# Window attention followed by a dynamic depthwise convolution: the order of the work within a slot

**Profiler page.** How to read it: one execution, slowest core, us unless ns; L and a number is a source line. 1 busy time by engine, 2 the same in 40 slices (tenths; PEclk the granted TensorE clock), 3 DMA queues, 4 the chain that set the end, 5 groups by cost and what they waited for, 6 DMA issues and landing times.

```text
span 1737.6 us, 49278 instructions
## 1 busy us (share of the span) xinstructions
PE 1484.7 (85%) x19664; PEld 1057.8 (61%) x19664; DVE 1311.8 (75%) x2393; ACT 1075.8 (62%) x1734; POOL 1047.6 (60%) x850
## 2 busy tenths in 40 slices
PE   0099999994989999996798999999498999999776
PEld 0057776773566767775465777767356777777545
DVE  2369999994468999996456999998446888988634
ACT  0057788762457777784365777776145778777334
POOL 1038888882027888886004888888202789888600
PEclk9999999997999999998898999999699999999888
DMA  4312223322451322223543222322254121111165
GB/s 126 104 33 62 56 55 88 74 67 55 105 164 45 97 60 60 56 58 80 105 117 117 62 56 57 97 64 67 59 109 152 40 56 38 37 38 38 32 129 170
DMA packets 97341, 134.07 MB, mean 77 GB/s; under 512 B 18664, under 2 KB 68040, under 8 KB 97096
## 3 DMA queue, kind: packets, MB, share of 16 engines
q1 hardware_dynamic: 92104, 105.78, 23.4%
q10 hardware_dynamic: 5120, 26.74, 6.9%
HBM read 78.07 MB, written 27.70 MB: 61 GB/s over the span
## 4 chain that ended last, share of the span: by engine, by line
PE 50%; DVE 16%; POOL 11%; issue 10%; DMA 5%; SPq 3%; ACT 2%; POOLq 0%; DVEq 0%; ACTq 0%
PE ps_t L916 7%; PE ps_s L903 6%; PE ps_s L1008 5%; POOL area L355 5%; PE ps_o L929 5%; PE ps_qk L886 5%; DVE area L689 4%; PE ps_vy L938 4%; PE ps_vy L939 4%; PE ps_qk L882 3%; PE ps_vy L892 3%; DVE sm L698 3%; DMA chunk<-in_x 3%; PE ps_t L945 2%; POOL area L369 2%
## 5 line engine op out<-in xcount | busy, mean ns | idle before, releaser
L355 POOL TENSOR_TENSOR area<-area,mx 128x768 f32<-128x768 f32 x256 | 376.8, 1472 | 282.0 <-DVE mx L694 282.0
L360 POOL TENSOR_TENSOR area<-area,rc 128x768 f32<-128x768 f32 x256 | 376.5, 1471 | 52.9 <-DVE rc L702 52.8
L457 ACT ACTIVATE area<-area 128x768 f32<-128x768 f32 x256 | 215.8, 843 | 187.6 <-POOL area L355 186.8
L689 DVE TENSOR_TENSOR area<-ps_s,bias 128x768 f32<-128x768 f32 x256 | 244.9, 957 | 96.1 <-PE ps_s L903 90.1
L694 DVE TENSOR_REDUCE mx<-area 128x12 f32<-128x768 f32 x256 | 244.0, 953 | 8.9
L698 DVE TENSOR_REDUCE sm<-area 128x12 f32<-128x768 f32 x256 | 242.5, 947 | 3.8
L461 ACT ACTIVATE area<-ps_t 128x768 f32<-128x768 f32 x256 | 203.2, 794 | 43.1 <-PE ps_t L916 43.0
L916 PE MATMUL ps_t<-idn,area 128*128 128x128 f32 x1536 | 225.6, 284 | 0.8
L938 PEld LDWEIGHTS ps_vy<-wp,area 96*128 96x128 f32 x1024 | 163.0, 194 | 75.7 <-issue 60.9
L938 PE MATMUL ps_vy<-wp,area 96*128 96x96 f32 x1024 | 200.5, 278 | 8.2 <-DVE v L710 4.9
L929 PEld LDWEIGHTS ps_o<-area,v 128*32 128x32 f32 x6144 | 125.5, 110 | 134.2 <-ACT area L461 101.7
(11 more groups left out here) (131 smaller groups left out, 2098.6 us busy)
## 6 DMA issues: line engine op xcount, KB each, us to landing
x<-x ACTq DMA_DIRECT2D x64, 408.0 KB, 7.4
chunk<-in_x SPq DMA_DIRECT2D x128, 192.0 KB, 2.6
area<-toep SPq DMA_DIRECT2D x192, 128.0 KB, 3.3
out<-x SPq DMA_DIRECT2D x60, 384.0 KB, 4.9
slab<-in_x SPq DMA_DIRECT2D x32, 576.0 KB, 4.3
slab<-in_x SPq DMA_DIRECT2D x32, 192.0 KB, 4.7
kk<-in_w SPq DMA_DIRECT2D x4, 441.0 KB, 3.7
out<-area SPq DMA_DIRECT2D x4, 384.0 KB, 4.1
```

The lines of the kernel that those rows point to most:

```text
L355: nc.gpsimd.tensor_tensor(s[i % 4], s[i % 4], mx[i % 4][:].unsqueeze(2).broadcast_to([P, GH, N]), ALU.subtract).then_inc(s_sub, 1)
L360: nc.gpsimd.tensor_tensor(s[i % 4], s[i % 4], rc[i % 4][:].unsqueeze(2).broadcast_to([P, GH, N]), ALU.mult).then_inc(s_p, 1)
L457: nc.scalar.activation(s[i % 4], s[i % 4], ACT.Exp).then_inc(s_exp, 1)
L689: tt(s[i % 4].rearrange("p (e j a) k -> p e j (a k)", e=2, a=2), ps_s[:, :, 0:2 * P].rearrange("p j (e n) -> p e j n", e=2), term, ALU.add ...
```

**Timings so far.**

- time, median of 3 runs (lowest to highest): 1738.19 us (1733.88 to 1739.11)
- the profiled execution: its time, its span: 1739.37 us, 1737.6 us
- busy share of the span: TensorE, VectorE, ScalarE, GpSimd: 85%, 75%, 62%, 60%
- busy share from 640 to 720 us, in an attention stage: TensorE, VectorE, ScalarE, GpSimd: 96%, 94%, 78%, 89%
- granted TensorE clock from 640 to 720 us: 1.00 of full speed
- multiplication by the reciprocal (L360, GpSimd), mean of one: 1471 ns
- maximum (L694), sum (L698), reciprocal (L702) on VectorE, from 560 to 780 us, mean of one: 953, 948, 228 ns
- output's addition (L721 and, for the edge column, L725), from 560 to 780 us: 12.2 and 3.6 us in 24 units
- waits of TensorE's products from 560 to 780 us: 6.2 us: 3.5 for the output's addition, 2.7 for the evacuated transposes

**Computes.**

```python
xs = jnp.roll(gn(x), (-4, -4), axis=(2, 3))           # windows of 8x8 tokens, 6 heads of 16
q, k, v = qkv(xs)
attn = jnp.einsum('bhqd,bhkd->bhqk', q * SCALE, k) + bias + MASK
out = jnp.einsum('bhqk,bhkd->bhqd', softmax(attn), v)
x = x + roll(out @ proj_w.T + proj_b, (4, 4))
...
x = x + dynamic_depthwise_conv(gn(x))
```

**Change tried.** In each slot TensorE multiplied in the order transposes, scores, dense products (keys and projection, or values and queries), values; the scores now come behind the dense products. VectorE now takes the sum and the reciprocal first, then the work of the unit, and the addition of the bias and the maximum last. Sum, reciprocal and multiplication are done one slot ahead of the transposes instead of two; the subtraction two slots ahead instead of three. The exponential stays two slots ahead, but ScalarE takes it after the evacuation of the transposes (and of the keys, or after the squares).

```diff
--- before.py
+++ after.py
@@ -379,10 +379,10 @@
                         i = 2 * k + h
                         n = WG * b + 2 * KU * r + i
                         left = 2 * KU - 1 - i if last else AHEAD
-                        if left >= AHEAD:
-                            sub_max(i + AHEAD, n + AHEAD)
-                        if left >= AHEAD - 1:
-                            mult(i + AHEAD - 1, n + AHEAD - 1)
+                        if left >= 2:
+                            sub_max(i + 2, n + 2)
+                        if left >= 1:
+                            mult(i + 1, n + 1)
                         if h == 1 and not (first and k == 0):
                             sums(b, r if k > 0 else r - 1, (k - 1) % KU)
 
@@ -395,10 +395,9 @@
                     pool.wait_ge(s_cleared, 3 + b)
                 else:
                     pool.wait_ge(s_cleared, 3)
-                for i in range(AHEAD):
+                for i in range(2):
                     sub_max(i, WG * b + i)
-                for i in range(AHEAD - 1):
-                    mult(i, WG * b + i)
+                mult(0, WG * b)
                 row(b, 0, True, False)
                 with pool.Fori(1, ROWS - 1) as r:
                     row(b, r, False, False)
@@ -503,12 +502,13 @@
                             if first and k == 1:
                                 wait_past(act, s_out[0], 32 * b)
                             evac_ot(ua - 1, (k - 1) % 2)
-                        if not (last and i + AHEAD - 1 >= 2 * KU):
-                            exp(i + AHEAD - 1, n + AHEAD - 1)
                         evac_pt(n)
+                        more = not (last and i + 2 >= 2 * KU)
                         if h == 0:
                             if not (last and k >= 2):
                                 evac_k(ua + 2, k % 2)
+                            if more:
+                                exp(i + 2, n + 2)
                             if not (last and k >= 1):
 
                                 wait_past(act, s_ymm, ua)
@@ -733,19 +735,9 @@
                         i = 2 * k + h
                         n = 2 * ua + h
                         left = 2 * KU - 1 - i if last else AHEAD
-                        if left >= AHEAD:
-                            ahead = i + AHEAD
-                            edge = ahead % (2 * KU) == 2 * KU - 1
-                            bottom = isinstance(r, int) and r + ahead // (2 * KU) == ROWS - 1
-                            add_bias(ahead, n + AHEAD, edge, int(bottom))
-                            row_max(ahead, n + AHEAD)
-                        if h == 1 and not (last and k == KU - 1):
-                            evac_v(ua + 1, (k + 1) % 2, 0)
-                        if left >= AHEAD - 1:
-                            row_sum(i + AHEAD - 1, n + AHEAD - 1)
-                            invert(i + AHEAD - 1, n + AHEAD - 1)
-                        if h == 1 and not (last and k == KU - 1):
-                            evac_v(ua + 1, (k + 1) % 2, 1)
+                        if left >= 1:
+                            row_sum(i + 1, n + 1)
+                            invert(i + 1, n + 1)
                         if h == 0:
                             if stats:
                                 row_chunk(b + 1, r, k)
@@ -756,14 +748,22 @@
                                     for j in range(1, BY // 2):
                                         wait_past(dve, s_out[j], 32 * b)
                                 evac_y(b, r if k > 0 else r - 1, (k - 1) % KU)
+                        elif not (last and k == KU - 1):
+                            for w in range(2):
+                                evac_v(ua + 1, (k + 1) % 2, w)
+                        if left >= AHEAD:
+                            ahead = i + AHEAD
+                            edge = ahead % (2 * KU) == 2 * KU - 1
+                            bottom = isinstance(r, int) and r + ahead // (2 * KU) == ROWS - 1
+                            add_bias(ahead, n + AHEAD, edge, int(bottom))
+                            row_max(ahead, n + AHEAD)
 
             def attention(b, stats):
                 for i in range(AHEAD):
                     add_bias(i, WG * b + i, False, 0)
                     row_max(i, WG * b + i)
-                for i in range(AHEAD - 1):
-                    row_sum(i, WG * b + i)
-                    invert(i, WG * b + i)
+                row_sum(0, WG * b)
+                invert(0, WG * b)
                 row(b, 0, True, False, stats)
                 row(b, 1, False, False, stats)
                 with dve.Fori(2, ROWS - 2) as r:
@@ -951,10 +951,6 @@
                         i = 2 * k + h
                         n = 2 * ua + h
                         transpose(i, n, DENSE if first and k < 2 else 0)
-                        if not (last and i + AHEAD >= 2 * KU):
-                            pe.wait_ge(s_add, n + AHEAD)
-                            u = (h + AHEAD) // 2
-                            scores((h + AHEAD) % 2, n + AHEAD, ua + u, (k + u) % 2)
                         if h == 0:
                             if not (last and k >= 2):
                                 keys(ua + 2, k % 2, (k + 2) % KU)
@@ -965,6 +961,10 @@
                                 val(ua + 1, (k + 1) % KU)
                             if not (last and k >= 1):
                                 queries(ua + 3, (k + 1) % 2, (k + 3) % KU)
+                        if not (last and i + AHEAD >= 2 * KU):
+                            pe.wait_ge(s_add, n + AHEAD)
+                            u = (h + AHEAD) // 2
+                            scores((h + AHEAD) % 2, n + AHEAD, ua + u, (k + u) % 2)
                         attend(h, n, ua, k % 2)
 
             def sample(b, last):
```

**Predicted.** The prediction took a loop of waits through VectorE, GpSimd and TensorE to bound the kernel: 9.3 us a unit, 0.13 us more in each of 128 units, 17 us in all, giving 1755 us, range 1712 to 1785 us.

**After the run.** Slower: a run takes 4.9% more time than it did.

The changed kernel takes 1823.3 us (1817.93 to 1830.69, four runs) against 1738.65 us beside it: a ratio of 1.0493, with a 95% interval of 1.0447 to 1.0539. It is 85 us slower, outside the range that was forecast.

What follows compares the result with a forecast made beforehand.

Steps and rivals of the forecast that it cites:

- The way that was forecast: The change closes a loop of waits across the engines, 0.13 us longer in each of 128 units: 17 us slower.
- The ring: Loop through VectorE, GpSimd and TensorE from one unit's maximum to the next: 9.3 us, 0.13 us more than before.
- the sum's last one: In the slot with the keys, 9.00 us plus three hand-overs at 0.08 us and a small one make 9.3 us.
- TensorE's gap: One of two 0.17 us delays of weight loads around the scores goes: 44 us if TensorE alone set the pace.
- The other side: Unseen slack in the loop; TensorE and VectorE set about 8.9 us a unit: 1705 us; chance of faster 0.27.

**Why the prediction was right in its direction and wrong in its size.**

The prediction said 1755 us, slower by 1%. The time is 1823.3 us, slower by 4.9%. **The main cause of the outcome is a wait that the prediction did not count: the statistics of a chunk of the next sample, which stand ahead of the output's addition, the bias and the maximum in VectorE's new order, wait for a load that SyncE issues behind larger ones, those of the slab (the input for a later row of windows).** With that load alone issued ahead of the slab's, the changed kernel takes 1769.59 us: 53.7 of the 85 us are gone. The way that was forecast accounts for some 28 us.

- **The ring.** The prediction found a loop of one unit: maximum, subtraction, multiplication, transposes, keys, projection, output's addition, bias, maximum (the ring); it summed it to 9.3 us from rows of before and forecast 17 us over the 9.17 us of before. This step held in its mechanism. Without the chunk's wait the units are 9.1 to 9.8 us, 9.4 on average, and the kernel is 28 us slower than before (ratio 1.0155, interval 1.0127 to 1.0183). The forecast was short for three reasons that the traces show. The 9.17 us came from 48 additions counted in 220 us; by the starts of the additions a unit of before takes 9.1 us. In one unit of each row GpSimd's sums for the second group norm, for which the prediction had no term, hold up a subtraction, the transposes wait 1.24 us for it, and the unit takes 9.8 us. And the last sample, without chunks, took only 284.8 us before against 288 to 289 us, so it had more to lose. Two runs, both with the chunk's load issued early and so set against 1769.59 us, show that the multiplication and the stretch from transposes to keys do lie on the ring: with half of the multiplication left out the kernel took 1708.4 us, and with the scores put back between transposes and keys 1860.0 us.
- **The step that failed** is the sum's last one: 9.00 us and three hand-overs between engines, which make 9.3 us, taken as the unit of all samples. The statistics of the next sample's chunk, and the wait for its load, have no term in it. Before, the bias and the maximum came ahead of the statistics in VectorE's slot, and the statistics waited 1.2 us for a chunk in all four attention stages. In the new order all work of the ring on VectorE stands behind them. Once a row of windows the chunk of 192 KB lands about 9 us after the slab's loads are issued (slab 768 KB, row copies of 816 KB beside it), while VectorE asks for it 6.4 us after them (626.73 - 620.34 us); before it asked 8.2 us after (680.11 - 671.91 us). That makes 24 waits and 62.3 us in the trace of the changed kernel, and 1.1 us with the chunk's load issued early.
- **The clock.** The prediction said nothing of TensorE's clock, which was granted in full around the change. After a wait for the chunk TensorE itself waits, and in seven units that follow one the clock is at half for some 3 us: these take 10.6 to 10.9 us in place of 9.1, about 12 us together. Four more units show a mean granted clock of 0.81 to 0.91. No run parts this from the wait; with the chunk's load issued early both went. The Trainium skill, TensorE: Matmul & The Clock Gate, HAM oscillation — how this bites in real kernels, tells of a kernel in which waits for DMA between bursts of products bring the clock down, so that the next burst starts at half rate. The trace agrees in the half rate after a wait, with 0.50 granted from 635.7 to 638.7 us; but TensorE waited there for GpSimd's multiplication, 1.72 us, which the late chunk had held up, and not for a DMA of its own.
- **TensorE's gap.** The prediction gave one gap of 0.17 us a slot back to TensorE, without a gain in time while the ring is longer. Both held: in the changed kernel the keys' weights load right behind those of the transposes, and a gap of 0.17 us is left between scores and values.
- **The other side** (slack that wasn't seen, 1705 us) did not come.

The rest of the account: the four attention stages lost 92 us from before to the changed kernel, while the profiled span grew by 78.5 us. The remaining 13.5 us were won outside, between the last bias addition of a stage and the first of the next; which part of the change did that, no run tells.

**What to carry to other kernels.**

When work moves in an engine's order, list what it now stands behind, and above all what there waits for a DMA: a short instruction of 0.69 us that nobody counts can hold up a whole ring. Then follow each semaphore around until it meets itself; where the sum of one turn is longer than the work of the busiest engine, it bounds the pace. Rows from before gave 9.3 us for it, and 9.1 to 9.8 us were measured. The cure for the wait moved one load in SyncE's order: the chunk's load, issued ahead of the slab's, was worth 53.7 us. The Trainium skill, DMA: Bandwidth & Descriptors, Rules for kernel authors, says to issue a DMA early and wait on it late. The runs here agree, with those 53.7 us.

**What the hardware showed that was not expected.**

In the changed kernel a chunk of 192 KB lands in 2.6 us in the median of all 128 loads, and in 8.6 us in the median of two issued behind the slab's loads with ScalarE's row copies beside them (661 to 671 us). The length of TensorE's wait did not by itself tell whether its clock fell. Behind a wait of 1.72 us it was at half for 3 us, and behind one of 1.49 us in the first sample the granted clock was 0.50 from 247.1 to 249.0 us. Behind one of 1.61 us in the third sample it was 1.00 from 1078 to 1079 us, and the transposes, at 1078.23 us, took 0.85 us. GpSimd's multiplication of half as many columns takes 828 ns for 1472, not half.
